# One feed-forward, graph-attention and transformer stack on eight cores: two bias additions become matrix products, two graph-attention steps change engine, and all engines get a new order

### What does this kernel compute?

```python
# layer 0
mod = t @ Wm + bm                       # six vectors: shift, scale, gate (twice)
y = y + gate_a * s5(ln(y) * (1 + scale_a) + shift_a)         # "s5"
h = gelu(y_mod @ W1 + b1)               # 256 -> 1024            "ff0"
y = y + gate_ff * (h @ W2 + b2)         # 1024 -> 256
# layer 1, "gat"
q_exp = where(row_zero, 0, q)
self_feat = concat([v, q_exp]) @ W_self.T + b_self
for d in range(2):
    qh = self_feat @ Wq[d].T + bq[d]    # queries, 256 wide
    kh = self_feat[:, :20] @ Wk[d].T + bk[d]
    w = softmax(where(mask, qh . kh / 4, NEG) + label_bias)
    output += (w @ self_feat[:, :20]) @ Wout[d] + bout[d]
x = v + relu(self_feat + output)
# layer 2: "ssm" (256 -> 256 -> 256) and "ff2" (256 -> 512 -> 256), both gated
# layer 3: "att" (one head), then
x = x_in + gelu(h @ mlp_w1 + mlp_b1) @ mlp_w2 + mlp_b2       # 256 -> 1024 -> 256   "ff3"
```

### What does the change do?

Three things are changed. The biases of ff0 and ff3 are opened as products in the output bank, eight more products of 128 x 256 per core, and the rows that GpSimd added to X, their load and the waits on them go. The rows nzq (the query part of gat) and the queries of its second direction are written by ScalarE instead of VectorE. And the order of calls is new on every engine, with the loads in a new order too. The arithmetic of every other call and the number of the products of zeros are as they were. The diff, cut: semaphore names, the packing of inputs, small changes of order late in the lists of TensorE and VectorE, and unchanged context are left out.

```diff
-PICK = ["ff2", "gat", "proj"]
-BIAS_ROWS = ["ff2", "gat", "proj", "gat"]
+PICK = ["ff0", "ff2", "gat", "ff3", "proj"]
+BIAS_ROWS = ["ff0", "ff2", "gat", "ff3", "proj", "gat"]
 HALF = QUAD // 2
...
+        def nzq(b):
+            return xn[:, T * b:T * (b + 1), :].rearrange("p t d -> p (t d)")
+
         def wait_out(eng, n, i):
...
             load_piece(2)
-            load(masks[:, :], A["masks"], L["masks"])
             load(wmod_3[:, :, :], A["wmod_3"], L["wmod_3"])
+            load_piece(4)
             load_adj(0)
...
             load_piece(3)
-            load(w_vproj[:, :, :], A["w_vproj"], L["w_att"])
+            load_piece(5)
+            load_piece(8)
+            load(masks[:, :], A["masks"], L["masks"])
+            load_piece(7)
+            load(w_gat_out[:, :, :], A["w_gat_out"], L["w_gat_out"])
+            load(w_gat_k[:, :, :], A["w_gat_k"], L["w_gat"])
             load_ssm()
-            load_piece(5)
-            load(w_gat_k[:, :, :], A["w_gat_k"], L["w_gat"])
-            load_piece(4)
-            load(long_bias[:, :, :], A["long_bias"], L["masks"])
-            load_bias()
-            load(w_gat_out[:, :, :], A["w_gat_out"], L["w_gat_out"])
-            load_piece(7)
-            load_piece(8)
             load_piece(6)
             load_piece(11)
+            load(w_vproj[:, :, :], A["w_vproj"], L["w_att"])
             load_piece(9)
+            load_piece(10)
             load_piece(12)
-            load_piece(10)
             store(0)
...
-            def ff0_gated_bias():
-                pool.wait_ge(L["masks"], 32)
-                pool.wait_ge(gates_ready, GATES.index("ff0"))
-                pool.tensor_tensor(ff0_gbias[:, :, :], gates[:, GATES.index("ff0") - 1, :, :],
-                                   long_bias[:, 0, :].unsqueeze(1).broadcast_to([P, B, D]), ALU.mult)\
-                    .then_inc(L["masks"], 1)
-
-            def add_bias(n, b):
-                own = slice(T * b, T * (b + 1))
-                pool.wait_ge(xn_ready[b], nth(n, T - 1) + 1)
-                if n == "ff0":
-                    pool.wait_ge(L["masks"], 33)
-                row = ff0_gbias[:, b, :] if n == "ff0" else long_bias[:, 1, :]
-                pool.tensor_tensor(X[:, own, :], X[:, own, :], row.unsqueeze(1).broadcast_to([P, T, D]), ALU.add)\
-                    .then_inc(long_bias_added[b], 1)
-
             def gat_weigh(b, t):
...
             constants()
+            clear_bias()
             inv_stds("s5", 0)
             inv_stds("s5", 1)
-            clear_bias()
             piece_lo(0)
...
             piece_lo(1)
+            inv_stds("ff0", 1)
             piece_lo(2)
-            inv_stds("ff0", 1)
             piece_lo(3)
-            ssm_gated_w(0)
-            ff0_gated_bias()
-            add_bias("ff0", 0)
             piece_lo(4)
             piece_lo(5)
-            add_bias("ff0", 1)
             piece_lo(6)
+            ssm_gated_w(0)
             piece_lo(7)
...
             inv_stds("att", 1)
+            piece_lo(11)
+            piece_lo(12)
             inv_stds("ff3", 0)
-            add_bias("ff3", 0)
-            piece_lo(11)
             inv_stds("ff3", 1)
-            piece_lo(12)
-            add_bias("ff3", 1)
...
                 act.wait_ge(L["small"], 16)
-                act.activation(dt_[:, :], col("log_step"), ACT.Exp).then_inc(s5_act_ready, 1)
+                act.activation(dt_[:, :], col("log_step"), ACT.Exp).then_inc(dt_ready, 1)
                 act.wait_ge(lam_ready, 1)
-                act.activation(mag[:, :], lam_dt[:, :], ACT.Exp).then_inc(s5_act_ready, 1)
+                act.activation(mag[:, :], lam_dt[:, :], ACT.Exp).then_inc(mag_ready, 1)
                 act.activation(sig[:, :, :], cond[:, :, 0:B], ACT.Exp, scale=-1.0).then_inc(silu_ready, 1)
...
                 act.wait_ge(angle_ready, 4)
-                act.activation(trig[:, :, :], sines[:, :, :], ACT.Sin).then_inc(s5_act_ready, 1)
+                act.activation(trig[:, :, :], sines[:, :, :], ACT.Sin).then_inc(trig_ready, 1)
...
+            def gat_nzq(b):
+                act.wait_ge(ga["nz_psum"], b + 1)
+                act.wait_ge(mod_ready, GROUP["q"] + 1)
+                for k in range(K):
+                    act.activation(nzq(b)[:, k * NTOK:(k + 1) * NTOK], PS[4 + b][:, 0:NTOK], ACT.Identity,
+                                   bias=col("b_self", k), scale=qpart[:, k, b:b + 1]).then_inc(ga["nzq"], 1)
+
+            def gat_q1(b):
+                act.wait_ge(ga["q1_psum"], b + 1)
+                for k in range(K):
+                    act.activation(QT[b][:, 1, k, :], XT[b][:, k * NTOK:(k + 1) * NTOK], ACT.Identity,
+                                   bias=col("bq", K + k)).then_inc(ga["q1_ready"], 1)
+
             def gat_exp(b, t):
...
             mod_rows("a")
+            bias_round()
             s5_modulate(0)
+            mod_rows("r")
             s5_scaled()
-            mod_rows("r")
             s5_diagonal(0)
-            piece_hi(0)
             mod_rows("q")
             s5_modulate(1)
+            piece_hi(0)
+            s5_result(0)
+            gate_rows(1)
             s5_diagonal(1)
-            s5_result(0)
+            piece_hi(1)
             mod_rows("2")
-            piece_hi(1)
             input_hi("ff0", 0)
             input_full("ff0", 0)
-            gate_rows(1)
             piece_hi(2)
...
             s5_result(1)
-            mod_rows("3")
             gate_rows(2)
             hidden("ff0", 0, 0)
+            mod_rows("3")
             gate_rows(3)
+            piece_hi(3)
             input_hi("ff0", 1)
-            piece_hi(3)
             input_full("ff0", 1)
+            hidden("ff0", 0, 2)
             hidden("ff0", 0, 3)
-            hidden("ff0", 0, 2)
             hidden("ff0", 1, 0)
+            piece_hi(4)
             hidden("ff0", 1, 1)
-            piece_hi(4)
             hidden("ff0", 1, 2)
...
             piece_hi(5)
+            gat_nzq(0)
             gat_self_hi(0)
+            gat_rsum(1)
             gat_key_rows(0)
-            bias_round()
-            gat_rsum(1)
+            gat_q1(0)
             gat_input_hi(1)
...
             gat_q0(0)
+            gat_nzq(1)
             gat_self_hi(1)
             gat_key_rows(1)
-            piece_hi(7)
             gat_exp(0, 0)
             gat_q0(1)
+            piece_hi(7)
+            gat_q1(1)
             gat_exp(0, 1)
...
             gat_wT(0, 1, 0)
+            gat_exp(1, 0)
             gat_wT(0, 1, 1)
-            gat_exp(1, 0)
             gat_exp(1, 1)
...
             gat_wT(1, 1, 0)
+            gat_wT(1, 1, 1)
             piece_hi(8)
-            gat_wT(1, 1, 1)
             ssm_input(0)
...
             input_full("att", 0)
+            att_queries(0)
             piece_hi(11)
-            att_queries(0)
             input_hi("att", 1)
...
             att_exp(0)
+            att_exps_copy(0)
+            piece_hi(12)
             att_queries(1)
-            att_exps_copy(0)
             att_exp(1)
...
             hidden("ff3", 0, 0)
-            piece_hi(12)
             input_hi("ff3", 1)
             input_full("ff3", 1)
+            hidden("ff3", 0, 2)
             hidden("ff3", 0, 3)
-            hidden("ff3", 0, 2)
             hidden("ff3", 1, 0)
...
                 if first:
+                    if n == "ff0" and b == 0:
+                        pe.wait_ge(bias_ready, 1)
                     if n == "ff0":
                         pe.wait_ge(x_ready[b], x_count("s5", T - 1))
-                    if n not in LONG:
-                        bias_in(n, out_of(n, T * b + t), t == 0)
-                fresh = first and n in LONG and t == 0
+                    bias_in(n, out_of(n, T * b + t), t == 0)
                 if n in LONG and b == 0:
...
             front_warm(2)
-            transposes("s5", 0)
-            front_warm(2)
-            transposes("s5", 1)
-            mod_rows_a()
             s5_open(0)
-            mod_columns("a")
             front_warm(2)
...
             front_warm(2)
+            transposes("s5", 0)
+            mod_rows_a()
+            transposes("s5", 1)
+            front_warm(2)
+            mod_columns("a")
+            s5_open(1)
             front_warm(2)
...
             mod_rows_r()
-            s5_open(1)
+            front_warm(2)
             mod_columns("r")
-            front_warm(2)
             gate_rows(0)
             mod_rows_q()
-            s5_skip(0)
             transposes("s5", 2)
...
             mod_columns("q")
+            s5_skip(0)
             s5_out_mm(0)
             s5_in_mm(1)
+            gate_rows(1)
             mod_rows_2()
-            gate_rows(1)
             transposes("ff0", 0)
             transposes("ff0", 1)
+            s5_skip(1)
             mod_columns("2")
-            s5_skip(1)
             s5_out_mm(1)
...
             up("ff0", 0, 1, ("h_lo", "w_lo"), last=True)
+            gate_rows(2)
             up("ff0", 0, 0, ("hi",), first=True)
```

(167 more changed lines are left out.)

### What does the profiler show before the change?

One profiled execution on the slowest core, in us unless ns is written; L12 is line 12 of the kernel. 1 busy time (PEld: TensorE's weight loads), 2 busy tenths in 40 slices (PEclk: granted clock), 3 DMA queues, 4 the chain that ended last, 5 costly groups with the idle time before them and its releaser, 6 DMA issues.

```text
span 163.6 us, 3275 instructions; the slowest of 8 cores (161.1 to 163.6 us)
## 1 busy us (share of the span) xinstructions
PE 153.1 (94%) x1229; PEld 132.2 (81%) x1229; DVE 107.8 (66%) x290; ACT 99.0 (60%) x214; POOL 54.9 (34%) x47
## 2 busy tenths in 40 slices
PE   6999959999999999989999999999979989899992
PEld 2456656979999989787889788988969868899991
DVE  0799988575788969999972574575744746416311
ACT  3253534999975537563538578958378077986700
POOL 3120321761980343256076574101010082540000
PEclk9999999999999999999999999999999999999999
DMA  4999999999617200007000510000000000000011
GB/s 115 230 311 349 331 314 312 338 312 339 194 41 183 73 0 4 0 2 260 0 0 4 176 80 0 4 0 0 0 6 0 0 0 2 4 0 0 4 64 64
DMA packets 5359, 16.84 MB, mean 103 GB/s; under 512 B 576, under 2 KB 1856, under 8 KB 4960
## 3 DMA queue, kind: packets, MB, share of 16 engines
q1 hardware_dynamic: 5344, 16.64, 31.9%
HBM read 16.11 MB, written 0.52 MB: 102 GB/s over the span
## 4 chain that ended last, share of the span: by engine, by line
PE 79%; DVE 10%; ACT 3%; issue 2%; DMA 2%; POOL 0%; DVEq 0%; ACTq 0%
PE bank L1047 18%; PE bank L1080 16%; PE bank L844 7%; PE bank L857 5%; PE bank L1247 4%; PE bank L866 3%; PE bank L860 3%; PE bank L886 3%; PE bank L1202 3%; DMA X<-in_x 2%; PE bank L1099 2%; PE bank L1004 2%; PE bank L1116 2%; PE bank L898 2%; PE bank L1218 2%
## 5 line engine op out<-in xcount | busy, mean ns | idle before, releaser
L482 POOL TENSOR_TENSOR w_lo_ff<-w_ring,w_hi_ff 128x1024 fp32r<-128x1024 f32 x10 | 23.8, 2382 | 26.1 <-ACT w_hi_ff L609 26.1
L496 POOL TENSOR_TENSOR rstd<-var_eps,half_neg 128x2 f32<-128x2 f32 x12 | 8.4, 698 | 46.1 <-DVE var_eps L1512 29.3
L675 ACT ACTIVATE g_hi<-bank,first 128x256 fp32r<-128x256 f32 x40 | 17.7, 519 | 9.0 <-PE bank L1047 9.0
L1721 DVE TENSOR_TENSOR g_lo<-bank,g_hi 128x512 fp32r<-128x512 f32 x20 | 13.3, 687 | 10.5 <-ACT bank L678 10.3
L1080 PE MATMUL bank<-w_hi_ff,g_hi 128*128 128x256 f32 x80 | 19.7, 284 | 0.0
L1080 PE MATMUL bank<-w_lo_ff,g_hi 128*128 128x256 f32 x80 | 19.6, 283 | 0.0
L678 ACT ACTIVATE bank<-bank,first 128x256 f32<-128x256 f32 x40 | 17.3, 504 | 0.0
L1080 PEld LDWEIGHTS bank<-w_hi_ff,g_hi 128*128 128x128 f32 x80 | 15.3, 191 | 0.1
L866 PE MATMUL bank<-quiet 128*128 128x512 bf16 x44 | 14.1, 460 | 1.3 <-POOL quiet L467 1.3
L1080 PEld LDWEIGHTS bank<-w_lo_ff,g_hi 128*128 128x128 f32 x80 | 15.3, 191 | 0.0
L1047 PE MATMUL bank<-h_hi,w_hi_ff 128*128 128x256 f32 x80 | 13.6, 292 | 1.6 <-issue 1.0
(11 more groups left out here) (227 smaller groups left out, 368.3 us busy)
## 6 DMA issues: line engine op xcount, KB each, us to landing
w_ring<-in_piece SPq DMA_DIRECT2D x12, 512.0 KB, 6.0
wmod<-in_wmod SPq DMA_DIRECT2D x1, 1536.0 KB, 16.7
wmod_r<-in_wmod_r SPq DMA_DIRECT2D x1, 1024.0 KB, 10.5
wmod<-in_wmod SPq DMA_DIRECT2D x1, 1024.0 KB, 22.2
adj<-in_adj SPq DMA_DIRECT2D x2, 440.0 KB, 22.9
w_qpart<-in_w_qpart SPq DMA_DIRECT2D x1, 768.0 KB, 12.1
X<-in_x SPq DMA_DIRECT2D x2, 256.0 KB, 5.2
wmod_a<-in_wmod_a SPq DMA_DIRECT2D x1, 512.0 KB, 5.5
```

The costliest lines, as they stand in the source:

```text
L482: pool.tensor_tensor(piece(w_lo, i), w_ring[:, i % RING, 0:PIECES[i][2]], piece(w_hi, i), ALU.subtract).then_inc(w_lo_ready, 1)
L496: pool.tensor_tensor(rstd[:, own], var_eps[:, own], half_neg[:, :], ALU.pow).then_inc(rstd_ready[b], 1)
L675: act.activation(g_hi[b][:, 2 * j + i, :], bank[:, i * NTOK:(i + 1) * NTOK], MLPS[n][1], bias=col(f"{n}_b1", 2 * j + i)).then_inc(g_ready[ ...
L1721: dve.tensor_tensor(g_lo[b][:, 2 * j:2 * j + 2, :].rearrange("p m n -> p (m n)"), PS[2 + u][:, :], g_hi[b][:, 2 * j:2 * j + 2, :].rearrang ...
```

### What were the times without the change?

| what | before |
|---|---|
| time, median of 3 (lowest to highest) | 164.69 us (164.47 to 164.88) |
| profiled execution, its time / span of its slowest core | 165.75 us / 163.6 us |
| spans of the eight cores | 161.1 to 163.6 us |
| granted TensorE clock, mean of a core | 0.998 to 1.0 |
| TensorE busy | 153.1 us (94%) |
| VectorE / ScalarE / GpSimd busy | 107.8 (66%) / 99.0 (60%) / 54.9 us (34%) |
| chain that ended last | TensorE 79%, VectorE 10%, ScalarE 3%, issue 2%, DMA 2% |

### What did the forecast say?

TensorE was taken to bound the kernel, busy 153.1 of 163.6 us. Terms 1.0 - 1.2 - 0.5 - 0.5 = -1.2 us, with 0.3 us taken back, gave 163.8 us, 8 times in 10 between 161.9 and 165.8 us.

### Faster or slower?

The kernel now needs 1.5% more time.

| | before | after |
|---|---|---|
| time, median (lowest to highest), 4 runs each | 164.78 us (164.47 to 167.43) | 167.48 us (166.33 to 174.58) |
| ratio after / before | | 1.0148, 95% interval 1.0099 to 1.0197 |
| profiled execution, its time / slowest span | 165.75 / 163.6 us | 167.58 / 165.6 us |
| TensorE / VectorE / ScalarE / GpSimd busy | 153.1 / 107.8 / 99.0 / 54.9 us | 155.5 / 101.1 / 102.2 / 48.6 us |

What follows compares the result with a forecast made beforehand.

Steps and rivals of the forecast that it cites:

- a single term of 0.3 us for all new waits: Whole kernel: 0.3 us taken back from the summed gain for new small waits of the new order.
- 2.2 us of gains from the new order: TensorE's waits in s5, gat and att: shorter by 1.2, 0.5 and 0.5 us through the new order of calls.
- eight bias products cost 1.0 us: TensorE, where it has no gap: eight added bias products at 0.12 us each on the chain, +1.0 us.
- moving work from VectorE to ScalarE gains nothing by itself: 52 to 72 us: VectorE is freed, but TensorE never waited for it there; the work fits on ScalarE; no gain.
- The gain of 1.2 us counted in s5: s5: TensorE's 1.9 us wait for the scan's gated output shrinks, as s5_gated(0) now precedes ff0's second modulation; -1.2 us.
- The gain of 0.5 us counted in gat for the queries: gat: TensorE's 0.6 us wait for the queries goes, since gat_q(1, 0) is issued earlier; -0.5 us.
- The premise that TensorE never has a gap from 52 to 72 us: ff0 and gat's first half: TensorE busy without a gap from 40 to 72 us, so moving work between other engines gains nothing.
- The gain of 0.5 us counted in att: att: waits for xn and the gap at 139 us shrink, with less GpSimd work ahead of the last rstd; -0.5 us.
- The other side as forecast: Long VectorE step recurs in s5, scan states still hold TensorE, ScalarE's queries hold the scores: 165.6 us; slower had chance 0.30.

### Why was the prediction wrong?

163.8 us was predicted, 161.9 to 165.8 us as the range, and faster as the likeliest outcome; 167.48 us was measured, 1.5% slower.

**The main cause of the slowdown is that on the slowest core TensorE's clock fell, and that it waited for a late load.** Together these cost 1.75 us of the 2.75 us in the table below (2.7 us between the measured medians); 1.0 us is left, of which the eight bias products take 0.85 us. The prediction had a single term of 0.3 us for all new waits and none for the clock, and 2.2 us of gains from the new order that did not come. The parts, by the slowest core outside the pairs with a lowered clock (median over executions, taken in different sessions):

| kernel | executions | slowest core, us |
|---|---|---|
| before | 23 | 162.3 |
| changed, load early, vp_row between the narrow products | 7 | 163.3 |
| changed, load early | 12 | 164.05 |
| changed | 10 | 165.05 |

**The clock was not in the sum.** The new order of TensorE in gat puts 48 narrow products (at most 64 rows and 48 columns) in a row, where before four wide products (vp_row) stood between two groups of 24. After such a row the granted clock fell from 1.0 to 0.50 (2.4 to 1.2 GHz) for about 3 us. In every one of the 10 executions of the changed kernel at least one core had a fallen clock, not always the same ones, and the kernel's time is that of the slowest core. From gat's transposed weights to the first ssm product an undisturbed core took 12.78 us and a core that fell without waiting for the load 14.43 us: 1.65 us. With the narrow products put in a row in the kernel before, and nothing else changed, 18 of 76 cores fell, at a cost of 1.5 us each. With vp_row put back between them in the changed kernel (and the load early) none of 30 did, where 22 of 74 had fallen with the load early alone. On the slowest core the fall is worth 0.75 us in the table, since a fast core can fall and cost little.

The Trainium skill, "TensorE: Matmul & The Clock Gate", section "Part 1: The HAM clock gate", has a hardware block that sets the clock "based on how busy the PE has been recently", with 1.2 and 2.4 GHz as the two levels. The trace agrees on the levels. By the profile's own measure, though, TensorE was fully busy: 1.00 of 1.00 us from 78 to 79 us and from 79 to 80 us on a core whose clock fell at 79.8 us. The Trainium skill, "Perfetto Trace Analysis", section "Identifying the Most-Contended Engine", holds the busy share of matrix products for a poor measure of how close TensorE is to its roofline and names that of the weight loads as a better one; here that one too stood at 1.00 and 0.96 us in the same two microseconds, so neither gave a warning of the fall.

**The late load was missed.** It was not noticed that the new order of loads puts w_vproj, which had been issued at 11 to 12 us, behind a weight piece that waits for a ring buffer. On the slowest core it was issued at 74.4 us and landed 7.7 us later, 0.8 us after TensorE was ready for it. With the load put early, the ratio went from 1.0148 (1.0099 to 1.0197) to 1.0072 (1.0010 to 1.0134), fallen cores from 164.7 to 163.8 us, and the slowest core by 1.0 us. The fall does not need the wait, as just as many cores fell without it. But five of the six fallen cores in two traces of the changed kernel fell inside the wait or 0.1 us after it, and every core that waited 0.34 us or more fell, so on those the wait most likely had a part in it; whether it would be enough without the narrow row stays open.

**The step "eight bias products cost 1.0 us" was right.** Leaving them out took undisturbed cores from 162.7 to 161.85 us, 0.85 us. TensorE was busy for 12.00 of 12 us from 40 to 52 us in ff0 and had no gap there in which they could hide.

**The step "moving work from VectorE to ScalarE gains nothing by itself" fits.** VectorE's busy time fell by 6.7 us and ScalarE's rose by 3.2 us. Without the bias products and with the load early, undisturbed cores took what those of before take, 161.85 against 161.9 us. No run moved this work alone. The same two numbers say that the gains which the prediction added up to 2.2 us came to nothing on these cores.

**The gain of 1.2 us counted in s5 was wrong.** The wait of 1.9 us of TensorE for the gated output of the scan was read from the slowest core of before. Of its eight cores it is the only one with that wait. Its time from the first s5 product to the first of ff0 went from 18.49 us to the 16.63 us that every core takes after; over all eight cores the median went from 16.91 to 16.63 us, 0.3 us.

**The gain of 0.5 us counted in gat for the queries was mis-sized.** The wait went from 0.6 to 0.3 us on every core. Two shorter waits of 0.2 us each, for VectorE, are new, and up to the transposed weights gat takes 0.3 us more. From there to the first ssm product an undisturbed core takes 0.7 us less, but four products of 1.0 us (vp_product) now stand behind that point, so this shows no gain. The premise that TensorE never has a gap from 52 to 72 us also came from the slowest core alone, which reaches that wait only at 72.5 us: the seven others of before were busy for 19.36 to 19.43 of those 20 us, and after all eight are for 19.31 to 19.35.

**The gain of 0.5 us counted in att was wrong.** The gap of 1.0 us ahead of ff3 is still 1.0 us, though no bias addition stands in GpSimd's list there, so that was not its cause. The waits for xn, over the whole span, went from 1.8 to 1.4 us. From the first ff2 product to ff3's second layer the kernel takes 0.4 us more (45.71 to 46.11 us).

**The other side as forecast** (only the bias products remain, 165.6 us) gives the right size for the undisturbed cores: they lose 0.6 to 1.0 us against those of before. That is luck in part, for the ways it named did not occur: the small VectorE step of s5 was back at 0.17 us, and the wait for the queries was halved. On the slowest core the fall and the wait come on top.

### What carries over to other kernels?

When products are put in a new order, look at their shapes in each stretch of a few microseconds, not only at whether TensorE is busy: keep wide products between groups of narrow ones, and look at the clock and span of every core, since one fallen core in eight can set the time. Size an expected gain from all cores, as a wait on the profiled one may be that core's alone, and so may the absence of a gap. When a list of loads is reordered, follow each load to its first user, above all those that now stand behind a load that waits for a ring buffer.

### What did the runs show of the hardware that had not been expected?

TensorE's clock can fall to half with no gap in its work. With 48 products of 64 x 48 or less in a row, 2.87 us, put into the kernel before, it did so on 18 of 76 cores, and on others with the same list it did not. On core 7 of the changed kernel the low stretch began at 79.8 us, and the clock was mostly back at full (0.91) in the microsecond from 83 us. Where TensorE waited 0.34 us or more for a load soon after such a row, the clock fell on five of five traced cores. The same load of 512 KB, issued between 73.5 and 74.5 us on all eight cores, took 4.6 us to land on one core and 7.7 us on another.
